# A two-layer graph kernel: block 0 of the first layer read turned, its two products summed apart

### What does this kernel compute?

```python
# x: (2048, 256) f32; adj: (2048, 2048) f32, sparse, with a full diagonal
mask = adj > 0
head = mask / max(sqrt(sum(mask * mask, -1)), 1e-12)      # "pos" times "scale"
inc  = adj + head
x    = layernorm(x + (inc @ x) / sum(inc, -1))            # layer 0
x    = layernorm(x + gnn(x, adj))                         # layer 1, not touched by the change
```

### What does the change do?

For block 0 the host gives adj turned (`adj_t0`), so its rows come as the stationary operand of the matmul. ScalarE rounds it to a high half, VectorE takes the low half and the 0/1 matrix `pos`; no transposes are made. `adj @ x` and `pos @ x` are summed in two PSUM tiles: five matmuls a tile instead of three. x's halves have two columns more, ones and zeros in the high half, so that the sums hold row sums and counts. A last step (`direct_sum`) combines them with the scale. The order of the lists changes too: x's first quarter is loaded ahead of block 0's second half; x's low halves are shared out differently between GpSimd and VectorE; block 1's last turn is made ahead of its second product; VectorE takes block 2's second scaled sum and first low half ahead of block 0's statistics.

```diff
@@ loads
             load_part(0, 0)
+            load_x(0)
             load_part(0, 1)
-            load_x(0)
             sp.wait_ge(part_in[0][0], 16)
             load_x(1)
-            sp.wait_ge(part_in[0][1], 16)
+            sp.wait_ge(x_in[0], 16)
             load_part(1, 0)
             load_part(1, 1)
-            sp.wait_ge(x_in[0], 16)
+            sp.wait_ge(part_in[0][1], 16)
             load_x(2)
@@ GpSimd
-            scale_of(0)
-            pool.wait_ge(inc_done, through(0, 3))
-            for t in range(QT + QT // 2):
+            for t in range(QT, 2 * QT):
                 x_to_lo(t)
             scale_of(1)
-            for t in range(2 * QT, NB):
+            for t in range(2 * QT, 3 * QT + QT // 2):
                 x_to_lo(t)
             scale_of(2)
+            scale_of_0()
             rsqrt_of_var(0)
             w_to_lo(0)
             w_to_lo(1)
@@ ScalarE
+            direct_hi(0)
             x_to_hi(0)
-            split_hi(0, 0)
-            split_hi(0, 1)
+            direct_hi(1)
             x_to_hi(1)
-            split_hi(0, 2)
-            split_hi(0, 3)
             half_count(1)
@@ VectorE
+            def direct_count():
+                dve.wait_ge(posacc_done, 1)
+                nc.vector.tensor_copy(cnt_0[:, :], pos_acc[:, D:D + 1]).then_inc(cnt0_done, 1)
+
+            def direct_sum():
+                dve.wait_ge(scale0_done, 1)
+                dve.wait_ge(acc_done, 1)
+                nc.vector.scalar_tensor_tensor(out=deg_0[:, :], in0=cnt_0[:, :], scalar=scale_0[:, :], in1=acc[0][:, D:D + 1],
+                                               op0=ALU.mult, op1=ALU.add).then_inc(deg0_done, 1)
+                nc.vector.tensor_scalar(y[:, :], pos_acc[:, 0:D], scale_0[:, :], None, ALU.mult).then_inc(sum0_done, 1)
+                dve.wait_ge(deg0_done, 1)
+                nc.vector.reciprocal(rdeg[:, 0:1], deg_0[:, :]).then_inc(rdeg0_done, 1)
+                dve.wait_ge(sum0_done, 1)
+                nc.vector.tensor_tensor(y[:, :], acc[0][:, 0:D], y[:, :], ALU.add).then_inc(sum0_done, 1)
+                dve.wait_ge(sum0_done, 2)
+                dve.wait_ge(rdeg0_done, 1)
+                nc.vector.scalar_tensor_tensor(out=y[:, :], in0=y[:, :], scalar=rdeg[:, 0:1], in1=x1[:, 0, :],
+                                               op0=ALU.mult, op1=ALU.add).then_inc(y_done, 1)
...
-            count_part(0, 0)
-            count_part(0, 1)
-            count_sum(0)
-            for i in range(4):
-                build_inc(0, i)
-            split_lo(0, 0)
-            split_lo(0, 1)
-            split_lo(0, 2)
+            direct_pos(0)
+            direct_lo(0)
+            x_to_lo(0, QT)
+            direct_pos(1)
+            direct_lo(1)
             count_part(1, 1)
-            split_lo(0, 3)
-            degree(0)
-            degree_inverse(0)
             count_sum(1)
-            x_to_lo(QT + QT // 2, 2 * QT)
             build_inc(1, 0)
             build_inc(1, 1)
+            split_lo(1, 0)
             build_inc(1, 2)
-            split_lo(1, 0)
+            split_lo(1, 1)
             build_inc(1, 3)
-            split_lo(1, 1)
+            x_to_lo(3 * QT + QT // 2, NB)
             split_lo(1, 2)
             count_part(2, 1)
             count_sum(2)
             degree(1)
             split_lo(1, 3)
             build_inc(2, 0)
-            residual(0)
+            direct_count()
             degree_inverse(1)
+            build_inc(2, 1)
+            direct_sum()
+            split_lo(2, 0)
             layer_norm_stats(0)
             layer_norm_moments(0)
-            build_inc(2, 1)
-            normed(0)
-            split_lo(2, 0)
             degree(2)
             degree_inverse(2)
+            normed(0)
             turned_x1_lo(0)
@@ TensorE
             pe.wait_ge(id1, 1)
-            keep_busy(52)
-            turn(0, 0)
-            turn(0, 1)
-            turn(0, 2)
-            first_products(0, "hh")
-            turn(0, 3)
-            first_products(0, "lh")
-            first_products(1, "hh")
-            first_products(1, "lh")
-            first_products(0, "hl")
-            keep_busy(12)
-            first_products(1, "hl")
-            first_products(2, "hh")
-            first_products(2, "lh")
+            keep_busy(32)
+            pe.wait_ge(x_pad, 3)
+            direct_products(0, ("hh", "ph", "lh"))
+            direct_products(0, ("pl", "hl"))
+            direct_products(1, ("hh", "ph", "lh"))
+            keep_busy(8)
+            direct_products(1, ("pl", "hl"))
+            direct_products(2, ("hh", "ph", "lh"))
             turn(1, 0)
-            first_products(3, "hh")
-            first_products(3, "lh")
             turn(1, 1)
-            first_products(2, "hl")
+            direct_products(3, ("hh", "ph", "lh"))
             turn(1, 2)
+            direct_products(2, ("pl", "hl"))
             inc_product(1, 0)
+            turn(1, 3)
             inc_product(1, 1)
-            first_products(3, "hl").then_inc(acc_done, 1)
-            turn(1, 3)
+            direct_products(3, ("pl", "hl"))
             score_weights()
             inc_product(1, 2)
```

More of the change, by code:

```diff
@@ L5, with two_layer_gnn @@
 P = 128
-def two_layer_gnn(nc, x, adj, adj_t, w_cat, wt_sa, a_cols, bias_row, out):
+def two_layer_gnn(nc, x, adj, adj_t, adj_t0, w_cat, wt_sa, a_cols, bias_row, out):
     F32, F32R, I8 = mybir.dt.float32, mybir.dt.float32r, mybir.dt.int8
@@ L30, in parts @@
     def parts(b):
-        return 4 if b < 2 else 2
+        return 4 if b == 1 else 2
     def through(b, i):
-        return 4 * min(b, 2) + 2 * max(b - 2, 0) + i + 1
+        return 4 * (min(b, 2) - 1) + 2 * max(b - 2, 0) + i + 1
     ALL_PARTS = through(L, 1)
@@ L88, in two_layer_gnn @@
         rdeg = sb("rdeg", [P, 2], F32)
+        cnt_0, cntg_0, scale_0, deg_0 = [sb(f"{name}_0", [P, 1], F32) for name in ("cnt", "cntg", "scale", "deg")]
         stats, mv = sb("stats", [P, 6], F32), sb("mv", [P, 2], F32)
@@ L108, in two_layer_gnn @@
         pos = [sb(f"pos{i}", [P, N], I8, one) for i in range(2)]
-        x_hi, x_lo = sb("x_hi", [P, NB, D], F32R, one), sb("x_lo", [P, NB, D], F32R, one)
+        x_hi, x_lo = sb("x_hi", [P, NB, EC], F32R, one), sb("x_lo", [P, NB, EC], F32R, one)
         blk_hi, blk_lo = sb("blk_hi", [P, NB, P], F32R, one), sb("blk_lo", [P, NB, P], F32R, one)
@@ L134, in two_layer_gnn, with pos_0 @@
         ps_x, ps_h = g_out[:, 0, 0:D], g_out[:, 1, :]
+        direct = rows[:, 0, :]
+        hi_0 = x1_hi[:, NB // 2:, :].rearrange("p t (k c) -> p (t k) c", c=P)
+        lo_0 = x1_lo[:, NB // 2:, :].rearrange("p t (k c) -> p (t k) c", c=P)
+        pos_acc = g_out[:, 0, 0:EC]
+        def pos_0(t):
+            return h_lo[:, NB // 2 + t // 2, t % 2 * P:(t % 2 + 1) * P]
         rows_in = sem("rows_in")
@@ L139, in two_layer_gnn @@
         w_in, wt_in, a_in, b_in = sem("w_in"), sem("wt_in"), sem("a_in"), sem("b_in")
+        hi0_done, lo0_done, pos0_done, x_pad = sem("hi0_done"), sem("lo0_done"), sem("pos0_done"), sem("x_pad")
+        posacc_done, cnt0_done, cntg0_done = sem("posacc_done"), sem("cnt0_done"), sem("cntg0_done")
+        scale0_done, deg0_done, rdeg0_done, sum0_done = sem("scale0_done"), sem("deg0_done"), sem("rdeg0_done"), sem("sum0_done")
         id0, id1, h_pad, half_set = sem("id0"), sem("id1"), sem("h_pad"), sem("half_set")
@@ L214, in load_part @@
                 cs = slice(i * HALF, (i + 1) * HALF)
-                sp.dma_start(rows[:, b, cs], adj_b[b][:, cs]).then_inc(part_in[b][i], 16)
+                sp.dma_start(rows[:, b, cs], (adj_b[b] if b > 0 else adj_t0)[:, cs]).then_inc(part_in[b][i], 16)
             def store_left(g):
@@ L252, in _ @@
                 once(sp, rows_in, 16 * (b - 3))
-                sp.wait_ge(inc_done, through(b - 3, parts(b - 3) - 1))
+                if b == 3:
+                    sp.wait_ge(lo0_done, 2)
+                    sp.wait_ge(pos0_done, 2)
+                else:
+                    sp.wait_ge(inc_done, through(b - 3, parts(b - 3) - 1))
                 sp.dma_start(rows[:, b % 3, :], adj_b[b]).then_inc(rows_in, 16)
@@ L300, in _, with scale_of_0 @@
             pool.memset(h_lo[:, :, D:D + 2].bitcast(F32), 0.0).then_inc(h_pad, 1)
+            pool.memset(x_hi[:, :, D:D + 1].bitcast(F32), 1.0).then_inc(x_pad, 1)
+            pool.memset(x_hi[:, :, D + 1:D + 2].bitcast(F32), 0.0).then_inc(x_pad, 1)
+            pool.memset(x_lo[:, :, D:D + 2].bitcast(F32), 0.0).then_inc(x_pad, 1)
             pool.wait_ge(half_set, 1)
+            def scale_of_0():
+                pool.wait_ge(cnt0_done, 1)
+                pool.tensor_scalar(cntg_0[:, :], cnt_0[:, :], float(2 * N), COUNT_EPS, ALU.min, ALU.max).then_inc(cntg0_done, 1)
+                pool.wait_ge(cntg0_done, 1)
+                pool.tensor_tensor(scale_0[:, :], cntg_0[:, :], minus_half[:, 0:1], ALU.pow).then_inc(scale0_done, 1)
             def scale_of(b):
-                once(pool, scale_done, b)
```

(96 more changed lines are left out.)

### What does the profiler show before the change?

One profiled execution on the slowest core, in us unless ns is written; L12 is line 12 of the kernel. 1 busy time (PEld: TensorE's weight loads), 2 busy tenths in 40 slices (PEclk: granted clock), 3 DMA queues, 4 the chain that ended last, 5 costly groups with the idle time before them and its releaser, 6 DMA issues.

```text
span 354.9 us, 6559 instructions
## 1 busy us (share of the span) xinstructions
PE 341.7 (96%) x2472; PEld 322.1 (91%) x2472; DVE 279.7 (79%) x494; ACT 265.6 (75%) x369; POOL 67.0 (19%) x120
## 2 busy tenths in 40 slices
PE   8887999999999999998999999999999999999993
PEld 8887999999999999987899989898999899898992
DVE  3898988888888888677888658987669976588775
ACT  2766788888778885678999849988869998497630
POOL 1686222222232223220000001100003000020012
PEclk9999999999999999999999999999999999999998
DMA  7985333334337301522632311431302623111001
GB/s 242 320 296 188 126 121 119 120 98 171 120 120 148 120 1 37 201 86 72 165 124 91 118 61 60 162 138 59 120 0 89 209 66 114 62 59 61 0 17 44
DMA packets 13375, 40.16 MB, mean 113 GB/s; under 512 B 3360, under 2 KB 5536, under 8 KB 11680
## 3 DMA queue, kind: packets, MB, share of 16 engines
q1 hardware_dynamic: 13344, 39.74, 34.3%
HBM read 37.63 MB, written 2.11 MB: 112 GB/s over the span
## 4 chain that ended last, share of the span: by engine, by line
PE 80%; DVE 9%; DMA 3%; ACT 2%; POOL 2%; issue 2%; SPq 0%; POOLq 0%; ACTq 0%; DVEq 0%
PE e_acc L872 15%; PE e_acc L874 15%; PE e_acc L873 15%; PE agg L872 7%; PE agg L874 7%; PE agg L873 7%; DMA rows<-adj 3%; PE e_acc L867 3%; PE agg L867 3%; PE g_out L872 2%; PE g_out L874 2%; PE g_out L873 2%; DVE e_lo L717 2%; DVE e L712 1%; DVE ct_lo L707 1%
## 5 line engine op out<-in xcount | busy, mean ns | idle before, releaser
L872 PE MATMUL e_acc<-h_hi,e_hi 128*128 128x258 f32 x256 | 72.4, 283 | 0.0
L874 PE MATMUL e_acc<-h_hi,e_lo 128*128 128x258 f32 x256 | 72.4, 283 | 0.0
L873 PE MATMUL e_acc<-h_lo,e_hi 128*128 128x258 f32 x256 | 72.4, 283 | 0.0
L872 PE MATMUL e_acc<-x_hi,blk_hi 128*128 128x256 f32 x240 | 69.2, 288 | 0.7 <-DVE blk_lo L568 0.7
L873 PE MATMUL e_acc<-x_lo,blk_hi 128*128 128x256 f32 x240 | 67.8, 283 | 0.0
L874 PE MATMUL e_acc<-x_hi,blk_lo 128*128 128x256 f32 x240 | 67.8, 282 | 0.0
L717 DVE TENSOR_TENSOR e_lo<-e,e_hi 128x1024 fp32r<-128x1024 f32 x32 | 39.2, 1224 | 20.4 <-ACT e_hi L483 20.3
L872 PE MATMUL agg<-ct_hi,x_hi 128*128 128x512 f32 x128 | 50.8, 396 | 0.9 <-DVE ct_lo L707 0.9
L874 PE MATMUL agg<-ct_hi,x_lo 128*128 128x512 f32 x128 | 50.5, 395 | 0.0
L873 PE MATMUL agg<-ct_lo,x_hi 128*128 128x512 f32 x128 | 50.5, 395 | 0.0
L873 PEld LDWEIGHTS e_acc<-h_lo,e_hi 128*128 128x128 f32 x256 | 48.4, 189 | 1.2
(11 more groups left out here) (101 smaller groups left out, 677.4 us busy)
## 6 DMA issues: line engine op xcount, KB each, us to landing
c<-adj_t SPq DMA_DIRECT2D x32, 512.0 KB, 3.3
rows<-adj SPq DMA_DIRECT2D x13, 1024.0 KB, 4.9
rows<-adj SPq DMA_DIRECT2D x6, 512.0 KB, 5.6
x<-x SPq DMA_DIRECT2D x4, 512.0 KB, 6.4
out<-z SPq DMA_DIRECT2D x3, 512.0 KB, 3.2
sl_rows<-sl_scratch SPq DMA_DIRECT2D x4, 256.0 KB, 4.8
w_f<-w_cat SPq DMA_DIRECT2D x1, 520.0 KB, 5.2
out<-z SPq DMA_DIRECT2D x4, 128.0 KB, 1.7
```

The source lines that it names most:

```text
L872: nc.tensor.matmul(dst, hi, mv_hi, start=start, stop=False)
L873: nc.tensor.matmul(dst, hi, mv_lo, start=False, stop=False)
L874: return nc.tensor.matmul(dst, lo, mv_hi, start=False, stop=stop)
```

### How fast was the old version?

| | us |
|---|---|
| median of 3 runs | 358.23 (357.63 to 358.49) |
| the profiled execution's own time | 356.85 |
| its span in the trace | 354.9 |
| TensorE matmul busy | 341.7 (96%) |
| VectorE busy | 279.7 (79%) |
| ScalarE busy | 265.6 (75%) |
| GpSimd busy | 67.0 (19%) |
| TensorE's share of the chain that ended last | 80% |

### What was predicted before the run?

TensorE was taken to bound nearly the whole kernel, VectorE's chain and loads its start. A 1.7 us gain at block 2's first scaled sum, given back before block 0's norm, left +0.4 us: 358.5 us, range 356.9 to 360.0.

### Faster or slower?

Slower: a run takes 0.55% more time than it did.

| | before | after |
|---|---|---|
| median of 20 runs, us | 357.50 (356.72 to 359.88) | 359.76 (358.49 to 361.76) |
| ratio, 95% interval | | 1.0055 (1.0042 to 1.0069) |
| the profiled execution's own time, us | 356.85 | 359.04 |
| its span in the trace, us | 354.9 | 356.9 |
| TensorE's wait before block 0's normed result is turned, us | 0.95 | 4.22 |

The changed kernel is 0.55% slower by the ratio, about 2.0 us; the two medians differ by 2.26 us. The range of 356.9 to 360.0 us holds the median; the likeliest case, 358.5, was too low.

What follows compares the result with a forecast made beforehand.

Steps and rivals of the forecast that it cites:

- the likeliest case: Whole kernel: 358.5 us, with chances of faster 0.25, same 0.52, slower 0.23.
- block 2's first scaled sum: VectorE, block 2: begins at about 26.3 us instead of 27.98 through block 1's earlier last turn, gain 1.7 us.
- VectorE's longer way to the norm: VectorE before block 0's norm: added work gives the 1.7 us back; moments begin near 32.6 us instead of 30.16.
- the sum of +0.4 us: Start of block 2's first product: near 35.2 us instead of 34.80, after the norm ends near 35.0.
- The gain ahead of block 1's first scaled sum: VectorE between counting block 1 and its first scaled sum, before at 17.61 us: loses work, 1.0 to 1.4 us.
- The added matmuls: TensorE, block 0: 32 matmuls net of 16 turns, some 2 us, mostly where it would wait for loads anyway.
- The way to slower that the prediction named: TensorE falls behind in block 1, block 0's last products come late, chain ends 1.5 us later, 359.9 us; slower 0.23.
- The rule that the end moves as block 2's first product does: TensorE, busy from 36 us on: the end moves by as much as that product's start, 34.80 us before.

### Why was the prediction right in its range and short by 1.3 us?

The main cause of the loss: block 0's norm, for whose turn TensorE waits before block 2's product, ends 3.4 us later, and every later block of the first layer moves with it (turn of the normed result at 37.11 us instead of 33.67, end of the layer at 147.23 instead of 143.74). Two things make it so.

- **ScalarE's list.** The prediction let block 2's first scaled sum (`build_inc(2, 0)` on VectorE) begin at about 26.3 us, since TensorE turns block 1's last part earlier. The turn was early (23.55 us), but ScalarE rounds that part (`split_hi(1, 3)`) only after the signs of block 3 (`signs(3)`), and those waited for block 3's rows until 25.12 us. The scaled sum began at 28.15, 1.85 us later than predicted. This is the step that failed: the prediction followed TensorE and VectorE and left out what stood ahead on ScalarE's list. Before the change the signs began at 24.16 us and ended at 26.07, and the part to be rounded was turned only at 26.12, so this order cost nothing. With ScalarE's two operations swapped the scaled sum began at 25.40 and the kernel took 358.22 us where the kernel before took 358.84, ratio 0.9983 (0.9958 to 1.0008); with the rows loaded earlier instead it took 358.53 us against 358.54, ratio 1.000 (0.9968 to 1.0032). Either removes the measured 0.55%.
- **VectorE's longer way to the norm.** The prediction held that the second scaled sum, a copy, five small operations and a low half ahead of the moments (mean and variance for the norm) give the gain back. That stood: 6.3 us were forecast from the first scaled sum of block 2 to the moments, and 6.41 were measured (28.15 to 34.56); GpSimd then took 0.95 us, half of 1.9, and the norm 1.36. The close total is partly luck, since the sum had no term for VectorE's wait of 0.71 us for GpSimd's scale; the small operations were shorter than allowed for (1.51 us for the five instead of 1.7). Before, the way from that scaled sum to the norm's start was 4.26 us; it is 7.54. With the scale's part of the combination left out it was 6.24, and the ratio 1.0014 (0.9985 to 1.0042).

So without ScalarE's wait the change comes out about even, as the sum of +0.4 us had it: with the swap, a start of block 2 that is 2.6 us earlier than before the change pays for most of a way to the norm that is 3.3 us longer.

That the range held is in part luck. It was set on three runs of the kernel before with a median of 358.23 us; twenty gave 357.50. The forecast change was +0.4 us, the measured one is about 2.0, and the same range set on 357.50 would have ended at 359.3, below the measured 359.76.

- **The gain ahead of block 1's first scaled sum**, forecast at 1.0 to 1.4 us, measured 1.23 (17.61 to 16.38).
- **The added matmuls** were said to fall where TensorE waits anyway. They do: with 24 of the 32 left out the ratio was 1.0064 (1.0036 to 1.0093). The way to slower that the prediction named, TensorE falling behind with its longer block 0, gave a time near the measured one, 359.9 us, by a mechanism that did not act: block 0's last products had ended at 26.5 us, and the combination that uses them began at 31.47, held by GpSimd's scale.
- **The rule that the end moves as block 2's first product does** was the prediction's frame. The product was forecast at about 35.2 us and came at 37.30, 2.50 later than before the change; the time grew by 2.0 to 2.3 us, near that. At the end of the first layer the shift is 3.49 us, though, as the norm's turn has it.
- **The granted clock** was not thought of. After 4.22 us without a matmul it was 0.50 from 38 to 41 us, so TensorE ran at 1.2 instead of 2.4 GHz. The Trainium skill's page "TensorE: Matmul & The Clock Gate", section "What's actually happening", states these two levels, and that an idle TensorE falls to the lower; this trace agrees. With 36 transposes put into the wait the clock stayed at 1.00, and the kernel was not measurably faster (ratio 1.0055, 1.0021 to 1.0088): the stretch from the norm's turn to block 15's second turn became 0.42 us shorter only, since VectorE works from the same late norm.

What stays open: at the end of the first layer the two traces stand 3.49 us apart, at the end of the span 2.0, and the medians differ by 2.26. Part of it is the second layer, whose code is the same: from its first to its last low half of the exponentials it took 173.9 us in the trace before and 172.5 in that after, and up to 175.1 in other traces of this study. One trace for each kernel does not tell how much of this belongs to the change. The moved loads and the new sharing of x's low halves were not tested by themselves either.

### What carries over to other kernels?

When a producer is moved earlier on one engine, read the list of the engine that consumes it: an operation standing ahead that waits for a load can swallow the whole gain, and swapping two entries or issuing the load earlier gave it back here. A step taken out of one block's start is paid for at its end if the parts then have to be combined on the engine that carries the chain; weigh both ends in the same sum. Before filling a TensorE wait to hold its clock, see whether another engine works from the same late value; here one did, and the filling took some 0.4 us out of the first layer and nothing measurable off the time.

### What did the runs show of the hardware that was not expected?

- The landing of one 1,024 KB load, issued behind the same queue of loads at 17.8 to 18.9 us, took from 6.15 us (before, 18.00 to 24.15) over 7.34 (after) to 8.93 (with fewer matmuls, 18.14 to 27.07). In the five traces of the changed kernel and its variants that keep ScalarE's order and the load's place, block 2's first scaled sum began 3.03 us after the signs of block 3 each time: every tenth of that spread went into the chain.
- Transposes by the identity held the clock. The Trainium skill's page "TensorE: Matmul & The Clock Gate", section "Part 4: PE-mode transpose", says that the full clock does not engage for the transpose mode, which does not count as TensorE work in the same way. Here 36 of them in the wait kept it at 1.00 where it fell to 0.50 without them; the measurement decides for these. The profile lists them as matmuls with the identity and does not show whether they run in the mode that the page means.
- Block 0's norm, 128x256, took 1.36 us beside GpSimd's subtraction of the weights (two operations from 35.62 us on, about 1.3 us each), and the norms of blocks 1 to 14 took 0.41 us. The page "GPSIMD Engine Reference" of the Trainium skill, section "Specifications", says that GpSimd shares its SBUF interfaces with VectorE; the rows fit that, but no run here moved the subtraction away.
